# Attention and quantised feed-forward kernel: context and maxima turned by VectorE, maxima through DRAM, first unit's stacks loaded in projection

## What was changed

The context bank is turned by one VectorE transpose in blocks of 32x32, which leaves queries in partitions within each block and the head in the partition group; its reciprocal follows one reduction later, the division is GpSimd's, and the store goes out as one DMA for each head. The negated maxima are turned by VectorE in the same way, stored to DRAM and loaded from there into the query stack. TensorE's transposes and ScalarE's two copies are gone; the ring has two idle turns ("free") in their place. Two query and two key stacks are tensors of their own; the first pair is allocated before projection, and 14 loads into it are issued there, two behind each of the chunks from the eighth on.

```diff
-CTX_TICK = HG * 2 + 2
-MAXT_TICK = HG * 13 + 3
+FREE_TICKS = (HG * 4, HG * 10)
+FIRST_CHUNK = 7
+FIRST_PIECES = 14
 ...
+                def load_first(n):
+
+                    if n == 0:
+                        sp.dma_start(keep["k_first"][6 * D:K_ALL, :], io["krows"]).then_inc(keep["first_loaded"], 16)
+                    elif n == 1:
+                        sp.dma_start(heads(keep["q_first"][6 * D:K_MAX, :]),
+                                     heads(io["qrows"][0:1].rearrange("g r t -> (g r) t"))).then_inc(keep["first_loaded"], 16)
+                    elif n < 2 + 6:
+                        row, p = (n - 2) * D, QUERY_PARTS[n - 2]
+                        sp.dma_start(heads(keep["q_first"][row:row + D, :]),
+                                     heads(part_rows("q")[p * D:(p + 1) * D, :])).then_inc(keep["first_loaded"], 16)
+                    else:
+                        row, p = (n - 8) * D, KEY_PARTS[n - 8]
+                        sp.dma_start(keep["k_first"][row:row + D, :],
+                                     part_rows("k")[p * D:(p + 1) * D, :]).then_inc(keep["first_loaded"], 16)
+
+                for c in range(CHUNKS):
+                    v, j = c // 2, c % 2
+                    chunk(v, j, v == CHUNKS // 2 - 1)
+                    if c == FIRST_CHUNK:
+                        for n in "qk":
+                            for i in range(2):
+                                sp.wait_ge(stored[n][i], STORES * 2)
+                    for n in range(2 * (c - FIRST_CHUNK), 2 * (c - FIRST_CHUNK) + 2):
+                        if 0 <= n < FIRST_PIECES:
+                            load_first(n)
 ...
+        qst = [keep["q_first"], sb("q_stack1", [K_ALL, ROW], bf16)]
+        kst = [keep["k_first"], sb("k_stack1", [K_ALL, ROW], bf16)]
 ...
-        ctxT = sb("ctxT", [P, QC])
-        ctxn = sb("ctxn", [P, QT, HG * D])
-        rden = sb("rden", [P, QT, HG])
+        turned = sb("ctx_turned", [P, QC // TURN, TURN])
+        ctxn = sb("ctxn", [P, QC // TURN, D])
+        rden = sb("rden", [P, QC // TURN])
         smax = sb("slot_max", [P, SLOTS])
         negm = sb("neg_max", [P, QT, HG])
-        mparts = sb("max_parts", [P, QT, 2, HG], bf16)
-        mrows = sb("max_rows", [2 * HG, QC], bf16)
+        mparts = sb("max_parts", [P, 2, HG, QT], bf16)
+        mrows = sb("max_rows", [P, TURN], bf16)
 ...
                 def store_max(it, j):
 
-                    sp.wait_ge(m_evac, 2 * it + j + 1)
-                    dst = qst[K_MAX:K_ALL, :].rearrange("r (a h t) -> r a h t", a=2, h=HG)
-                    dst = dst[:, bass.ds(unit(it) % 2, 1), :, bass.ds(((it % 2) * 2 + j) * QC, QC)]
-                    sp.dma_start(dst.rearrange("r a h t -> r (a h) t"), mrows[:, :]).then_inc(m_rows, 16)
-
-                cdst = scratch["ctx"].rearrange("(b c t p) (g e) -> b c g p t e", b=B, c=S // QC, p=P, g=NG)
+                    sp.wait_ge(m_turned, 2 * it + j + 1)
+                    sp.dma_start(scratch["max"].rearrange("r h (t n w) -> n (r h t) w", n=P // TURN, w=TURN), mrows[:]).then_inc(m_stored, 16)
+                    sp.wait_ge(m_stored, 16 * (2 * it + j) + 16)
+                    dst = qst[unit(it) % 2][K_MAX:K_ALL, :].rearrange("r (h t) -> r h t", h=HG)
+                    sp.dma_start(dst[:, :, ((it % 2) * 2 + j) * QC:((it % 2) * 2 + j + 1) * QC], scratch["max"]).then_inc(m_rows, 16)
+
+                cdst = scratch["ctx"].rearrange("(b c n w) (g h e) -> b c g h w n e", b=B, c=S // QC, w=TURN, g=NG, h=HG)
 
                 def store_ctx(it, j):
                     sp.wait_ge(ctx_norm, 2 * it + j + 1)
                     d = cdst[bass.ds(unit(it) // NG, 1), bass.ds((it % 2) * 2 + j, 1), bass.ds(unit(it) % NG, 1)]
-                    sp.dma_start(d.rearrange("b c g p t e -> p (b c g t) e"), ctxn[:]).then_inc(ctx_stored, 16)
-
-                def load_positions(par, done):
-                    sp.dma_start(kst[6 * D:K_ALL, par * ROW:(par + 1) * ROW], io["krows"]).then_inc(done, 16)
-
-
-                load_positions(0, first_loaded)
-                load_queries(0, 0, 0, QC, first_loaded)
-                load_keys(0, 0, first_loaded)
-                load_queries(0, 0, QC, S - QC, rest_loaded)
-                load_positions(1, rest_loaded)
+                    for h in range(HG):
+                        sp.dma_start(d[:, :, :, h:h + 1].rearrange("b c g h w n e -> (b c g h w) n e"),
+                                     ctxn[TURN * h:TURN * h + TURN]).then_inc(ctx_stored, 16)
+                load_rest()
 ...
+                def normalise(step, first):
+
+                    if not first:
+                        pool.wait_ge(ctx_stored, HEAD_STORES * step)
+                    pool.wait_ge(ctx_rden, step + 1)
+                    nc.gpsimd.tensor_tensor(ctxn[:], turned[:, :, 0:D], rden[:].unsqueeze(2).to_broadcast([P, QC // TURN, D]),
+                                            ALU.mult).then_inc(ctx_norm, 1)
+
                 for j in range(2):
                     copy(0, j)
-                with pool.Fori(1, LAST + 1) as it:
+                for j in range(2):
+                    pool.wait_ge(pv, KT * (1 + j))
+                    copy(1, j)
+                    normalise(j, j == 0)
+                with pool.Fori(2, LAST + 1) as it:
                     for j in range(2):
                         pool.wait_ge(pv, KT * (2 * it + j - 1))
                         copy(it, j)
+                        normalise(2 * it + j - 2, False)
+                for j in range(2):
+                    normalise(2 * LAST + j, False)
 ...
-                def max_transposes(step, bank):
-                    pe.wait_ge(m_lo, step + 1)
-                    out = ring[bank][:].bitcast(bf16)
-                    for t in range(QT):
-                        mm = nc.tensor.transpose(out[0:2 * HG, t * P:(t + 1) * P],
-                                                 mparts[:, t].rearrange("p a h -> p (a h)"), keep["ident16"][:])
-                    mm.then_inc(m_tr, 1)
 ...
-                            if t == MAXT_TICK and not last:
-                                n = RING_AT["maxt", 0]
-                                ring_free(n, step, exps, first)
-                                max_transposes(step + 1, n % 3)
-                            if t == CTX_TICK and not first:
-                                n = RING_AT["ctx", 0]
-                                ring_free(n, step, exps, first)
-                                pe.wait_ge(ctx_copied, step)
-                                for c in range(QT):
-                                    mm = nc.tensor.transpose(ring[n % 3][:, c * P:(c + 1) * P],
-                                                             ctxT[:, c * P:(c + 1) * P], keep["ident"][:])
-                                mm.then_inc(ctx_tr, 1)
                             n = RING_AT["score", t]
-                            if not (last and RING[n - 3][0] == "maxt"):
-                                ring_free(n, step, exps, first)
-                            strips(ring[n % 3], 0, K_ALL, kst, keys_of(at) + h * S + g * P,
-                                   qst, queries_of(at) + h * S).then_inc(score, 1)
+                            ring_free(n, exps, first)
+                            strips(ring[n % 3], 0, K_ALL, kst[half_of(at)], h * S + g * P,
+                                   qst[half_of(at)], queries_of(at) + h * S).then_inc(score, 1)
 ...
-                def evacuate_max(step):
-                    act.wait_ge(m_tr, step + 1)
-                    nc.scalar.copy(mrows[:], ring[RING_AT["maxt", 0] % 3][:].bitcast(bf16)[0:2 * HG, 0:QC]).then_inc(m_evac, 1)
-
-                def copy_ctx(step):
-                    act.wait_ge(pv, KT * (step + 1))
-                    nc.scalar.copy(ctxT[:], pvbank[:]).then_inc(ctx_copied, 1)
 ...
+                    by_head = negm[:].rearrange("p t h -> p h t")
                     dve.wait_ge(m_neg, step + 1)
-                    nc.vector.tensor_copy(mparts[:, :, 0, :], negm[:]).then_inc(m_hi, 1)
+                    if not (isinstance(step, int) and step == 0):
+                        dve.wait_ge(m_turned, step)
+                    nc.vector.tensor_copy(mparts[:, 0], by_head).then_inc(m_hi, 1)
                     dve.wait_ge(m_hi, step + 1)
-                    nc.vector.tensor_tensor(mparts[:, :, 1, :], negm[:], mparts[:, :, 0, :], ALU.subtract).then_inc(m_lo, 1)
-
-                def norm_ctx(step, first_store):
-
-                    a = ring[RING_AT["ctx", 0] % 3][:].rearrange("p (t h e) -> p t h e", t=QT, h=HG)
-                    dve.wait_ge(ctx_tr, step + 1)
-                    if not first_store:
-                        dve.wait_ge(ctx_stored, 16 * step)
-                    nc.vector.reciprocal(rden[:], a[:, :, :, D]).then_inc(ctx_rden, 1)
-                    dve.wait_ge(ctx_rden, step + 1)
-                    nc.vector.tensor_tensor(ctxn[:].rearrange("p t (h d) -> p t h d", h=HG), a[:, :, :, 0:D],
```

(148 more changed lines are left out.)

## The program it belongs to

```python
q, k, v = (split_heads(x @ W + b) for W, b in ...)        # 16 heads of 16
scores = einsum('bhqd,bhkd->bhqk', q, k) / 4 + alibi(h, k - q)
attn = softmax(scores, axis=-1)
ctx = einsum('bhqk,bhkd->bhqd', attn, v)
x = layernorm(x + ctx @ Wo + bo)
x = layernorm(x + fp4_linear(silu(fp4_linear(x, w_gate)) * fp4_linear(x, w_up), w_down))
```

## The kernel as it stood

| what | value |
|---|---|
| median of three runs | 3636.1 us |
| the profiled execution's own time | 3633.91 us |
| its span | 3632.1 us |
| TensorE busy, share of the span | 3555.3 us, 98% |
| VectorE busy | 3169.5 us, 87% |
| ScalarE busy | 2653.8 us, 73% |
| GpSimd busy | 577.4 us, 16% |
| TensorE clock granted, 170 to 190 us / 190 to 220 / 220 to 300 / 300 to 1000 | 0.64 / 0.50 / 0.79 / 1.00 of full speed |
| DMA share, 0 to 150 us (projection) / 300 to 1000 us | 0.80 / 0.12 |
| seven reciprocals of the context (L760), one a step, start | 1024.4 to 1280.6 us |
| the three VectorE steps that finish a step's maxima (L747 to L752), first start to the next reduction's | 1522.30 to 1522.83 us |

### Profiler output for the unedited kernel

One profiled execution on the slowest core, in us unless ns is written; L12 is line 12 of the kernel. 1 busy time (PEld: TensorE's weight loads), 2 busy tenths in 40 slices (PEclk: granted clock), 3 DMA queues, 4 the chain that ended last, 5 costly groups with the idle time before them and its releaser, 6 DMA issues. The chain is left out here.

```text
span 3632.1 us, 117395 instructions
## 1 busy us (share of the span) xinstructions
PE 3555.3 (98%) x44716; PEld 1721.1 (47%) x44716; DVE 3169.5 (87%) x3808; ACT 2653.8 (73%) x4945; POOL 577.4 (16%) x843
## 2 busy tenths in 40 slices
PE   9969999999999999999999999999999979999998
PEld 5514444444444444444444444444444436777776
DVE  7869999999998999999999999998998938888887
ACT  5628888888888888888888888888888863343343
POOL 0000000000000000000000000000000007777776
PEclk9969999999999999999999999999999999999999
DMA  8731111010201010101111010101010001111110
GB/s 209 193 55 30 24 23 29 17 37 11 41 5 41 5 41 11 36 17 29 23 23 30 17 34 14 41 5 41 5 41 5 6 28 34 41 42 39 41 42 22
DMA packets 104437, 129.52 MB, mean 36 GB/s; under 512 B 43324, under 2 KB 96212, under 8 KB 100972
## 3 DMA queue, kind: packets, MB, share of 16 engines
q1 hardware_dynamic: 104054, 123.41, 14.5%
HBM read 80.91 MB, written 41.94 MB: 34 GB/s over the span
## 5 line engine op out<-in xcount | busy, mean ns | idle before, releaser
L740 DVE TENSOR_REDUCE slot_max<-max_bank 128x1 f32<-128x1024 f32 x2048 | 2418.1, 1220 | 256.7 <-PE max_bank L563 252.5
L729 ACT ACTIVATE probs<-ring 128x512 f32<-128x512 f32 x4096 | 2236.4, 598 | 422.5 <-PE ring L563 371.0
L563 PE MATMUL ring<-q_stack,k_stack 104*32 104x512 bf16 x16384 | 1437.4, 379 | 11.5 <-ACT probs L729 6.4
L563 PE MATMUL max_bank<-k_stack,q_stack 102*32 102x512 bf16 x16384 | 1264.6, 383 | 26.8 <-DMA k_stack<-k_parts 20.6
L594 PE MATMUL pv_bank<-probs,v_step 128*32 128x512 f32 x8192 | 1060.2, 591 | 0.2 <-ACT probs L729 0.2
L563 PEld LDWEIGHTS max_bank<-k_stack,q_stack 102*32 102x32 bf16 x16384 | 446.7, 97 | 698.5 <-issue 302.6
L563 PEld LDWEIGHTS ring<-q_stack,k_stack 104*32 104x32 bf16 x16384 | 441.6, 95 | 682.7 <-ACT probs L729 319.4
L546 POOL TENSOR_TENSOR v_step<-ones 128x64 f32<-128x64 f32 x64 | 19.6, 306 | 2626.5 <-PE pv_bank L594 2626.4
L594 PEld LDWEIGHTS pv_bank<-probs,v_step 128*32 128x32 f32 x8192 | 251.6, 110 | 187.3 <-ACT probs L729 1.1
L961 PE MATMUL gu_bank<-gate_up_T,xqT 128*128 128x352 f32 x1024 | 329.2, 465 | 1.6 <-ACT xqT L1053 1.6
L961 PEld LDWEIGHTS gu_bank<-gate_up_T,xqT 128*128 128x128 f32 x1024 | 185.7, 191 | 98.4 <-ACT xqT L1053 14.9
(11 more groups left out here) (100 smaller groups left out, 2017.8 us busy)
## 6 DMA issues: line engine op xcount, KB each, us to landing
k_stack<-k_parts SPq DMA_DIRECT2D x96, 256.0 KB
q_stack<-q_parts SPq DMA_DIRECT2D x90, 256.0 KB
q_parts<-parts_q SPq DMA_DIRECT2D x64, 192.0 KB, 2.9
k_parts<-parts_k SPq DMA_DIRECT2D x64, 192.0 KB, 3.1
xT<-in_xT SPq DMA_DIRECT2D x16, 512.0 KB, 3.8
context<-ctxn SPq DMA_DIRECT2D x64, 128.0 KB, 2.0
ctx_in<-context SPq DMA_DIRECT2D x64, 128.0 KB, 2.0
x_in<-in_x SPq DMA_DIRECT2D x64, 128.0 KB, 2.1
```

The lines of the kernel that those rows point to most:

```text
L563: mm = nc.tensor.matmul(out[32 * s:32 * s + 32, cols:cols + QC], lhs[0:rows, at + 32 * s:at + 32 * s + 32], rhs[0:rows, rhs_at:rhs_at + QC ...
L729: nc.scalar.activation(probs[:, t % (2 * HG), :], ring[RING_AT["score", t] % 3][:], ACT.Exp).then_inc(exped, 1)
L740: nc.vector.tensor_reduce(smax[:, n:n + 1], mbank[n % 2][:], axis=AX.X, op=ALU.max).then_inc(mslot, 1)
```

## Measured

The edit saved 1.7% of the run time.

The changed kernel takes 3573.75 us (median of three runs, 3570.64 to 3573.78) against 3636.1 us before: ratio 0.9826, 95% interval 0.9804 to 0.9848, so 62 us less. The profiled executions differ by 60.4 us (spans 3632.1 and 3571.7).

A forecast was written before the change was run, and what follows sets the result against it. TensorE was taken to bound the attention loop; 3636 less 44 (steps) and 19 (first loads), plus 5 (projection traffic and last store), gave 3580 us, range 3555 to 3605.

The forecast's parts named there:

- TensorE sets the pace, and the steps fall by 0.7 us for 44 us in all: Attention loop: TensorE's groups follow every 2.60 us; a step falls from 42.7 to 42.0 us, 63 times, 44 us saved.
- VectorE's context turn of 0.62 us and reciprocal of 0.25 us stall TensorE by 0.3 us: Attention step, at the context: VectorE's turn and the reciprocal behind it exceed its slack of about 0.45 us, stalling 0.3 us.
- The maxima's longer finish stalls TensorE by 0.2 us: Attention step, at the maxima: VectorE's turn adds perhaps 0.2 us to the 0.53 us finish, with stalls of 0.2 us.
- Both of TensorE's jobs were counted as gains, 0.66 and 0.39 us and some waits: Attention step: transposes of context (0.66 us) and maxima (0.39 us), with small waits, make up 1.2 us that leaves TensorE.
- The first loads save 19 us: Start of attention: with the key stack filled during projection, TensorE begins near 184.5 instead of 203.91 us, saving 19 us.
- They cost projection 3 us by traffic: Projection: its transfers, at DMA share 0.8, get about 2 MB more, perhaps 3 us lost.
- The last context's hand-over costs 2 us more: Before the feed-forward part: the last context's store in four pieces of 64-byte runs costs some 2 us more.
- Rival: the maxima's two DMA trips hold the next step up: Attention steps: slow or delayed DMA trips make every step wait 1.5 us, about 3672 us in all; slower given 0.05.

## Review

### Why the prediction was right

The main cause of the 62 us is TensorE's time. It bounds attention, at one group of work (a key tile) every 2.60 us, and the change took the context's transposes from it. With four such transposes put back on TensorE and nothing else undone, an undisturbed step (one in which TensorE's loop of eight steps does not turn over) went from 41.89 to 42.58 us; the whole change made it 41.89 from 42.49. Over 63 steps the change gave 38.5 us. The second cause is the wait for the first unit's stacks: with those loads issued at the start of attention again, TensorE waited 21.35 us for them and the first maxima were finished 20.4 us later. The change itself brought TensorE's start from 203.91 to 184.12 us.

- **TensorE sets the pace, and the steps fall by 0.7 us for 44 us in all.** Right in kind, near in size. The mean interval fell from 42.62 to 42.01 us (2685.13 and 2646.62 us over 63), 0.61 each. The forecast started from 42.7 us a step and 1.2 us above sixteen bare groups; that reading took in one turn-over of the loop (an interval of 43.86 us). An undisturbed step took 42.49, which is 0.94 above, and both that and the stalls (0.33 instead of 0.5) were over-stated, so the difference came out near: in part that is luck. That ScalarE's two copies left too did not matter: with copies of the same size put back on it the kernel took 3574.54 us.
- **VectorE's context turn of 0.62 us and reciprocal of 0.25 us stall TensorE by 0.3 us.** The turn took 0.71 and the reciprocal 0.23 us, and the stall was nil: the group rhythm across them is unbroken (reductions at 1028.69 and, three groups on, at 1036.48 us). The turn and the reciprocal are parted by a reduction: they hold the reductions up by 0.63 and 0.15 us, and VectorE catches up by 0.24 us a group. That the parting is what made them free was not tried.
- **The maxima's longer finish stalls TensorE by 0.2 us.** Under-sized: about 0.33 us, since the finish (from its first operation to the next reduction) goes from 0.53 to 0.87 us in one piece. Without the turn a step took 41.58 us, with it 41.89, with a second one (a finish of 0.97 us) 41.97. Of 0.5 us of stalls forecast in all, 0.33 were there.
- **Both of TensorE's jobs were counted as gains, 0.66 and 0.39 us and some waits.** Only one was a gain. With the maxima on TensorE again an undisturbed step took 41.83 us, no longer than with VectorE's turn. In the kernel before, the two jobs cost about 0.70 and 0.24 us against the rhythm (VectorE's reductions at 1023.22 and 1026.52 us, and at 1049.89 and 1057.92 us). So the maxima's transposes were over-priced at their busy time of 0.39 us (the matmul behind them began 0.23 us after they did), and what they took was traded for 0.33 us of waiting for VectorE.
- **The first loads save 19 us.** 19.8 us in the traces. **They cost projection 3 us by traffic:** no, attention's first instruction moved from 183.90 to 184.08 us only, although the DMA share between 150 and 170 us rose from 0.69 to 0.94. The queries' stores took 3.2 instead of 2.9 us to land.
- **The last context's hand-over costs 2 us more.** 1.1 us: from the last product with the values to the first matmul of the feed-forward part it took 8.21 us before and 9.31 us after.
- **Rival: the maxima's two DMA trips hold the next step up.** They did not. In one step the turn began at 1063.11 us, the store was issued at 1063.35, the load at 1065.30, and the next step began near 1070; no wait for a DMA is listed between 300 and 2900 us.

The sum: 19.8 + 38.5 + 2.1 = 60.4 us between the spans, against 56 forecast (the forecast's own terms add up to 58).

The Trainium skill, in "VectorE: DVE Perf Modes", section "Rules for kernel authors", advises TensorE for a 128x128 transpose whose result may lie in PSUM. Here it was the dearer way, because TensorE bounds: four such fp32 transposes cost 0.69 us a step. The one VectorE turn of 0.71 us that replaced them cost nothing, but it is not the same turn: it works in blocks of 32x32, which was enough for this context.

### What to carry to other kernels

Take work from the engine that bounds, but ask for each piece what will stand in its place, and by how much it delayed the instruction behind it, for busy times of one engine can overlap. A piece whose place is taken by a wait for another engine saves less than that, or nothing. An engine with some slack can take in more work in pieces shorter than the lead that its partner has; a chain of small dependent operations between two of its long ones counts as one piece: chains of 0.53, 0.87 and 0.97 us gave steps of 41.58, 41.89 and 41.97 us here. Parting such a chain is worth a try; it was not tried here. When a kernel is altered to test a cause, compare undisturbed steps and not only totals, since the alteration can carry a cost of its own.

### What the runs showed of the hardware

The turn-over of TensorE's loop of eight steps cost 0.8 to 1.4 us in the kernel before (but for one of its seven turns, which cost nothing) and in the changed one. It cost 5 to 7 us in two variants that differ from the changed one by a few TensorE instructions a step (the one with four transposes a step put back for the context, the other with those of the maxima): TensorE stood for 3.15 us, until 1079.89 us, in the one with the maxima on TensorE, and its granted clock then read 0.50 (1.2 GHz) from 1080 to 1085.5 us and 1.00 (2.4 GHz) from 1088 us on. Behind the 0.77 us of the changed kernel, which end at 1070.67 us, the clock stayed at 1.00. Over six turns this made up some 30 us of each variant's total.

The Trainium skill, in "Runtime: NRT & Kernel Launch", section "Instruction fetch mechanics", says that a taken branch to a target outside the instruction memory's current window waits until the target's page is fetched. The trace agrees so far as it calls this idle time "issue" and shows one of this length only at every eighth step; the DMA records agree too. The queue of the kind "instruction" starts a load of 16 KB at 1076.29 us in the variant and at 1067.09 us in the changed kernel, and TensorE's next matmul comes 3.60 and 3.58 us behind it. What differs is the work that TensorE still had: its last matmul before the pause ends at 1076.74 us in the variant, 0.45 us behind the load's start, and at 1069.90 in the changed kernel, 2.81 us behind it. The same holds at all six turns of both variants (3.56 to 4.12 us from load to matmul, 3.15 to 3.73 us of pause). Why the load starts so late there was not tried and stays open, and so does proof that the load is what TensorE waits for.

Two block turns of 128x32 bf16 that VectorE issued one behind the other took 0.21 and 0.17 us, the second starting 0.13 us behind the first, so they overlap, where operations with a wait between them start some 0.22 us apart.
